# The third layer's experts: up products to SBUF, one root for two units, pairs unrolled

## The edit

It concerns `experts_norm` alone, and its call, which hands it `x` as spare memory.

- The loop is gone: all 32 units are written out, in the same order of experts and slots. The work is ordered by pairs of units.
- `up` has two banks in place of four. DVE moves each up product with its bias into SBUF (`move`, tile `hidden`); six units' tiles are kept, four of them in `spare` and two in `more`. The product with the root (`normalise`) and Gelu work in place there.
- ACT squares the moved tile from SBUF. POOL adds the four squares of a unit (`sum_squares`, three sums).
- PE then makes the mean for two units at once (`variance`): four products of 32 columns, the first unit in rows 0 to 63 of `var`, the second in rows 64 to 127. Ln and Exp run once for the pair (`root`). PE spreads the two roots to all partitions (`broadcast`, `spread`, two banks), DVE multiplies from there.
- PE's order for pair p (units v and v+1): transposes and up products of v+2, variance of p, up products of v+3, down products of v-2, spread of p, down products of v-1.

The diff, with the removed lines (the function as printed above) left out:

```diff
+def experts_norm(nc, w, w1, b1c, w2, x_slots, y_slots, spare):
     M = 4
+    C = 32
     TPE = x_slots.shape[0] // (E8 * TILE)
+    NV = E8 * TPE
+    NP = NV // 2
+    HR = 6
     with ExitStack() as ctx:
         def sb(name, shape, dt=F32):
             return ctx.enter_context(nc.sbuf_tensor("xl_" + name, shape, dt))
+        up = ctx.enter_context(nc.psum_tensor("xl_up", [P, 2, TILE], F32))
         var = ctx.enter_context(nc.psum_tensor("xl_var", [P, TILE], F32))
         turn = ctx.enter_context(nc.psum_tensor("xl_turn", [P, TILE], F32))
+        spread = ctx.enter_context(nc.psum_tensor("xl_spread", [P, 2, TILE], F32))
         down = ctx.enter_context(nc.psum_tensor("xl_down", [P, 2, 4, P], F32))
         xg = sb("xg", [P, 4, 4, P])
         xf = sb("xf", [P, 2, TILE])
+        more = sb("more", [P, 2, M, TILE])
+        sq = sb("sq", [P, 2, M, TILE])
         lg = sb("lg", [P, TILE])
         ri = sb("ri", [P, TILE])
         yo = sb("yo", [P, 2, 4, P])
+        (block, turned, xf_ready, up_ready, moved, sq_ready, added, summed, var_ready, lg_ready, ri_ready, spread_ready, hn_ready,
+         hg_ready, down_ready, y_ready, *rings) = ctx.enter_context(phase(
+             nc, "turned xf_ready up_ready moved sq_ready added summed var_ready lg_ready ri_ready spread_ready hn_ready "
+             "hg_ready down_ready y_ready x_in0 x_in1 x_in2 x_in3 y_out0 y_out1"))
         x_in, y_out = rings[:4], rings[4:]
+        xs_v = x_slots.rearrange("(v p s) c -> v p (s c)", p=P, s=4)
+        ys_v = y_slots.rearrange("(v p s) c -> v p (s c)", p=P, s=4)
+        def expert(v):
+            return v % E8
+        def rows_at(v):
+            return v // E8 + v % E8 * TPE
+        def hidden(v, m):
+            k = v % HR
+            return spare[:, (k * M + m) * TILE:(k * M + m + 1) * TILE] if k < 4 else more[:, k - 4, m]
         @block.sync
         def _(sp):
+            for v in range(NV):
+                if v >= 4:
+                    sp.wait_ge(turned, v - 3)
+                sp.dma_start(xg[:, v % 4].rearrange("p s c -> p (s c)"), xs_v[rows_at(v)]).then_inc(x_in[v % 4], 16)
+        @block.tensor
+        def _(pe):
+            def turn_tile(v):
+                pe.wait_ge(x_in[v % 4], (v // 4 + 1) * 16)
+                if v:
+                    pe.wait_ge(xf_ready, v)
+                for s in range(4):
+                    mm = nc.tensor.transpose(turn[:, s * P:(s + 1) * P], xg[:, v % 4, s], w["eye"])
+                mm.then_inc(turned, 1)
+            def up_unit(v):
+                pe.wait_ge(xf_ready, v + 1)
+                for m in range(M):
+                    n, k = v * M + m, expert(v) * M + m
+                    if n >= 2:
+                        pe.wait_ge(moved, n - 1)
+                    nc.tensor.matmul(up[:, n % 2], w1[:, k * P:(k + 1) * P], xf[:, v % 2], start=True, stop=True).then_inc(up_ready, 1)
+            def variance(p):
+                pe.wait_ge(summed, 2 * p + 2)
+                if p:
+                    pe.wait_ge(lg_ready, p)
+                for q in range(4):
+                    mm = nc.tensor.matmul(var[q * C:(q + 1) * C], w["mean"][:, 0:C], sq[:, q // 2, 0], start=True, stop=True)
+                mm.then_inc(var_ready, 1)
+            def broadcast(p):
+                pe.wait_ge(ri_ready, p + 1)
+                if p:
+                    pe.wait_ge(hn_ready, p * 2 * M)
+                for j in range(2):
+                    at = slice(2 * j * C, (2 * j + 1) * C)
+                    mm = nc.tensor.matmul(spread[:, j], w["first"][at], ri[at], start=True, stop=True)
+                mm.then_inc(spread_ready, 1)
+            def down_unit(v):
+                pe.wait_ge(hg_ready, (v + 1) * M)
+                if v >= 2:
+                    pe.wait_ge(y_ready, v - 1)
+                for s in range(4):
+                    for m in range(M):
+                        mm = nc.tensor.matmul(down[:, v % 2, s], hidden(v, m)[:, s * P:(s + 1) * P], w2[:, expert(v) * M + m],
+                                              start=m == 0, stop=m == M - 1)
+                mm.then_inc(down_ready, 1)
+            turn_tile(0)
+            turn_tile(1)
+            up_unit(0)
+            turn_tile(2)
+            up_unit(1)
+            for p in range(NP):
+                v = 2 * p
+                if p + 1 < NP:
+                    turn_tile(v + 3)
+                    up_unit(v + 2)
+                variance(p)
+                if p + 2 < NP:
+                    turn_tile(v + 4)
+                if p + 1 < NP:
+                    up_unit(v + 3)
+                if p:
+                    down_unit(v - 2)
+                broadcast(p)
+                if p:
+                    down_unit(v - 1)
+            down_unit(NV - 2)
+            down_unit(NV - 1)
+        @block.scalar
+        def _(act):
+            def squares(v):
+                for m in range(M):
+                    act.wait_ge(moved, v * M + m + 1)
+                    if v >= 2:
+                        act.wait_ge(var_ready, v // 2)
+                    nc.scalar.activation(sq[:, v % 2, m], hidden(v, m), ACT.Square).then_inc(sq_ready, 1)
+            def root(p):
+                act.wait_ge(var_ready, p + 1)
+                if p:
+                    act.wait_ge(ri_ready, p)
+                nc.scalar.activation(lg[:], var[:], ACT.Ln, scale=0.25, bias=w["eps_col"]).then_inc(lg_ready, 1)
+                act.wait_ge(lg_ready, p + 1)
+                if p:
+                    act.wait_ge(spread_ready, p)
+                nc.scalar.activation(ri[:], lg[:], ACT.Exp, scale=-0.5).then_inc(ri_ready, 1)
+            def gelu(v):
+                for m in range(M):
+                    k = expert(v) * M + m
+                    act.wait_ge(hn_ready, v * M + m + 1)
+                    nc.scalar.activation(hidden(v, m), hidden(v, m), ACT.Gelu, scale=w["eg"][:, k:k + 1],
+                                         bias=w["eb"][:, k:k + 1]).then_inc(hg_ready, 1)
+            squares(0)
+            squares(1)
+            for p in range(NP):
+                if p:
+                    gelu(2 * p - 2)
+                    gelu(2 * p - 1)
+                root(p)
+                if p + 1 < NP:
+                    squares(2 * p + 2)
+                    squares(2 * p + 3)
+            gelu(NV - 2)
+            gelu(NV - 1)
         @block.gpsimd
         def _(pool):
+            G = nc.gpsimd
+            def sum_squares(v):
+                pool.wait_ge(sq_ready, v * M + 2)
+                G.tensor_tensor(sq[:, v % 2, 0], sq[:, v % 2, 0], sq[:, v % 2, 1], ALU.add).then_inc(added, 1)
+                pool.wait_ge(sq_ready, v * M + 4)
+                G.tensor_tensor(sq[:, v % 2, 2], sq[:, v % 2, 2], sq[:, v % 2, 3], ALU.add).then_inc(added, 1)
+                pool.wait_ge(added, 2 * v + 2)
+                G.tensor_tensor(sq[:, v % 2, 0], sq[:, v % 2, 0], sq[:, v % 2, 2], ALU.add).then_inc(summed, 1)
+            def store(v):
+                pool.wait_ge(y_ready, v + 1)
+                pool.dma_start(ys_v[rows_at(v)], yo[:, v % 2].rearrange("p s c -> p (s c)")).then_inc(y_out[v % 2], 16)
+            sum_squares(0)
+            sum_squares(1)
+            for p in range(NP):
+                if p + 1 < NP:
+                    sum_squares(2 * p + 2)
+                    sum_squares(2 * p + 3)
+                if p:
+                    store(2 * p - 2)
+                    store(2 * p - 1)
+            store(NV - 2)
+            store(NV - 1)
             for n in range(2):
+                pool.wait_ge(y_out[n], NV // 2 * 16)
         @block.vector
         def _(dve):
             V = nc.vector
+            def copy_x(v):
+                dve.wait_ge(turned, v + 1)
+                if v >= 2:
+                    dve.wait_ge(up_ready, (v - 1) * M)
+                V.tensor_copy(xf[:, v % 2], turn[:]).then_inc(xf_ready, 1)
+            def move(v):
+                if v >= HR:
+                    dve.wait_ge(down_ready, v - HR + 1)
+                for m in range(M):
+                    n, k = v * M + m, expert(v) * M + m
+                    dve.wait_ge(up_ready, n + 1)
+                    V.tensor_scalar(hidden(v, m), up[:, n % 2], b1c[:, k:k + 1], None, ALU.add).then_inc(moved, 1)
+            def normalise(v):
+                dve.wait_ge(spread_ready, v // 2 + 1)
+                for m in range(M):
+                    dve.wait_ge(moved, v * M + m + 1)
+                    dve.wait_ge(sq_ready, v * M + m + 1)
+                    V.tensor_tensor(hidden(v, m), hidden(v, m), spread[:, v % 2], ALU.mult).then_inc(hn_ready, 1)
+            def add_bias(v):
+                dve.wait_ge(down_ready, v + 1)
+                if v >= 2:
+                    dve.wait_ge(y_out[v % 2], v // 2 * 16)
+                e = expert(v)
+                V.tensor_tensor(yo[:, v % 2], down[:, v % 2],
+                                w["eb2"][:, e * P:(e + 1) * P].unsqueeze(1).broadcast_to([P, 4, P]), ALU.add).then_inc(y_ready, 1)
```

(68 more changed lines are left out.)

72 lines of the change are left out of this document (removed).

## The program it belongs to

```
N = 8192; d = 128; H = 512; E = 8; capacity = 2 * N // E      # 2048 slots an expert
tok_expert, tok_weight = top_k(softmax(x_flat @ W_gate), 1)
tok = x_flat[top_idx]                                          # [E, capacity, 128]
h = einsum('ecd,edh->ech', tok, W1) + b1                       # up: 128 -> 512
h = layernorm(h) * ln1_g + ln1_b                               # over the 512
h = gelu(h, approximate=False)
out_e = einsum('ech,ehd->ecd', h, W2) + b2                     # down: 512 -> 128
outputs.at[top_idx].add(out_e * weight)
```

## Baseline

| what | value |
|---|---|
| time, median of 3 runs | 5507.51 us |
| lowest, highest | 5494.4, 5513.38 us |
| the profiled execution: its time | 5508.38 us |
| its span, first to last instruction in the profile | 5506.7 us |
| PE, DVE, ACT, POOL busy over the span | 73%, 66%, 48%, 49% |
| mean granted clock of TensorE, as a share of full speed | 0.873 |

### One profiled run, no edit

How to read it: one execution, slowest core, us unless ns; L and a number is a source line. 1 busy time by engine, 2 the same in 40 slices (tenths; PEclk the granted TensorE clock), 3 DMA queues, 4 the chain that set the end, 5 groups by cost and what they waited for, 6 DMA issues and landing times. The chain is left out here.

```text
span 5506.7 us, 48888 instructions
## 1 busy us (share of the span) xinstructions
PE 4003.3 (73%) x13473; PEld 1872.1 (34%) x13536; DVE 3614.4 (66%) x5230; ACT 2619.4 (48%) x3950; POOL 2702.0 (49%) x2042
## 2 busy tenths in 40 slices
PE   4443557988538873788888778998886877777776
PEld 1111323753325541233333234554332322222222
DVE  5999665134312222699999874454434299999999
ACT  3433221343237761666666434444425555555554
POOL 2666355036030004599999731111002088888887
PEclk7777668999669985899999989999997999999999
DMA  1000311212211102344444323232001134444443
GB/s 45 8 8 8 136 35 43 69 58 85 109 48 40 36 27 64 108 154 154 154 154 155 126 73 50 39 43 33 1 32 73 58 131 133 138 139 137 135 135 104
DMA packets 160147, 451.31 MB, mean 82 GB/s; under 512 B 28311, under 2 KB 51673, under 8 KB 156209
## 3 DMA queue, kind: packets, MB, share of 16 engines
q1 hardware_dynamic: 141168, 396.48, 23.1%
q0 software_dynamic: 18752, 52.26, 2.8%
HBM read 367.84 MB, written 81.26 MB: 82 GB/s over the span
## 5 line engine op out<-in xcount | busy, mean ns | idle before, releaser
L1557 ACT ACTIVATE mb_h<-m_dt,m_a_neg 128x512 f32<-128x512 f32 x1024 | 665.0, 682 | 724.0 <-DVE m_hc L1710 549.0
L1421 PE MATMUL mb_y<-m_hc,m_diag_y 128*128 128x512 f32 x1024 | 549.7, 671 | 268.9 <-POOL m_hc L1637 154.2
L1701 DVE TENSOR_TENSOR_SCAN mb_h<-mb_h,m_u 128x1024 f32<-128x1024 f32 x320 | 734.1, 2294 | 10.8 <-DVE mb_h L1690 0.5
L1658 POOL TENSOR_TENSOR m_u<-m_bsb,m_dtx 128x1024 f32<-128x1024 f32 x256 | 596.3, 2360 | 21.4 <-DVE mb_h L1701 14.7
L1421 PE MATMUL mb_y<-m_hc,w_common 128*128 128x512 f32 x1024 | 495.2, 623 | 146.3 <-DVE m_hc L1710 86.3
L1658 POOL TENSOR_TENSOR m_u<-m_bsb,m_xs 128x1024 f32<-128x1024 f32 x256 | 598.3, 2358 | 0.0
L1637 POOL TENSOR_TENSOR m_hc<-m_hs,m_csb 128x1024 f32<-128x1024 f32 x192 | 452.0, 2354 | 156.3 <-DVE m_hs L1701 154.7
L1701 DVE TENSOR_TENSOR_SCAN m_hs<-mb_h,m_u 128x1024 f32<-128x1024 f32 x192 | 437.5, 2279 | 0.2 <-POOL m_u L1658 0.2
L1421 PEld LDWEIGHTS mb_y<-m_hc,m_diag_y 128*128 128x128 f32 x1024 | 196.2, 207 | 615.4 <-POOL m_hc L1637 220.8
L1710 DVE TENSOR_TENSOR m_hc<-mb_h,m_csb 128x1024 f32<-128x1024 f32 x320 | 391.7, 1224 | 6.1 <-issue 1.8
L2174 DVE TENSOR_REDUCE at_mx<-at_ps_s 128x4 f32<-128x512 f32 (+1 forms) x256 | 243.0, 957 | 228.0 <-PE at_ps_s L1988 227.8
(11 more groups left out here) (480 smaller groups left out, 8627.2 us busy)
## 6 DMA issues: line engine op xcount, KB each, us to landing
m_bsb<-bc_rows SPq DMA_DIRECT2D x256, 512.0 KB, 4.9
m_csb<-bc_rows SPq DMA_DIRECT2D x256, 512.0 KB, 4.0
at_q<-q_parts SPq DMA_DIRECT2D x144, 128.0 KB
kept_x<-r SPq DMA_DIRECT2D x2, 4096.0 KB, 12.5
x_slots<-r1zeros SPq DMA_DIRECT2D x8, 1024.0 KB, 10.7
xg_xg<-x_slots SPq DMA_DIRECT2D x32, 256.0 KB, 2.7
y_slots<-xg_yo POOLq DMA_DIRECT2D x32, 256.0 KB, 2.3
x_slots<-r2zeros SPq DMA_DIRECT2D x8, 1024.0 KB, 10.0
```

The costliest lines, as they stand in the source:

```text
L1421: mm = nc.tensor.matmul(ps_y[:, h], weight, hc[:, q % RING, s], start=False, stop=g == GROUPS - 1 and s == SG - 1)
L1557: ins = nc.scalar.activation(ps_h[:, q % 2, s], dt[:, i % 2, h], ACT.Exp, scale=a_neg[:, n:n + 1])
L1658: nc.gpsimd.tensor_tensor(u[:, q % RING], bsb[:, n % RING], dtx[:, i % 2, h].unsqueeze(1).broadcast_to([P, SG, TILE]), ALU.mult).then_inc( ...
L1701: V.tensor_tensor_scan(flat(to), flat(ps_h[:, q % 2]), flat(u[:, q % RING]), 0.0, ALU.mult, ALU.add).then_inc(h_ready, 1)
```

## Timing with the edit

The kernel now needs 2.4% less time.

The changed kernel takes 5376.7 us (median of 4 runs, 5370.82 to 5389.84) where the kernel before takes 5510.44 (median of 4, 5494.4 to 5523.26): a ratio of 0.9762, 95% interval 0.9729 to 0.9795. The prediction was 5378, range 5352 to 5425, faster. Its profiled execution took 5370.82 us, span 5369.2.

What follows compares the result with a forecast made beforehand. A chain across engines was taken to bound the old stage, PE's list with its waits the new: 24.5 + 18.3 + 249.6 + 25.2 = 317.6 instead of 447.2 us, 129.6 less, so 5378 us, range 5352 to 5425.

Steps and rivals of the forecast that it cites:

- first transposes to first spread: Start of the stage: transposes, copy and first up products at PEclk 0.50, the rest at full clock; 24.5 us.
- first to second spread: First period of the stage, with no down products of a preceding unit to run; 18.3 us.
- thirteen periods: Middle of the stage: thirteen spread-to-spread distances at 19.2 us a pair, 249.6 us.
- last-but-one spread to the end: End of the stage, no up products left, ACT's chain setting the pace until the last bias sum; 25.2 us.
- The clock drawn for one pair: One pair's PE list placed in time from spread to spread with the other engines' hand-overs: 18.9 us, taken as 19.2.
- The wait at the third up product of an even unit: PE waits there for DVE's first move, which stands behind eight products, a bias sum and a copy; 1.35 us.
- The slack of the root: Exp on ACT ends at 13.8, wanted by the spread at 18.9: 5 us early; POOL's sums 6 us early.
- a drop of PE's clock in the stage: Named beforehand as showing the prediction wrong; PE's clock was expected to stay near 1.0 in the stage.
- The signs: Expected in the profile: spreads 19 to 20 us apart, PE above 88% busy, three table loads a pair, variance 1.06.
- B: DVE's moves come early enough, PE has no up waits and runs its own sum: 17.4 us a pair, 5355; chance 0.10.
- C: POOL's sums, each twice as long, set the pace: 21.0 us a pair, 5405, or near 22.5, 5425; chance 0.17.
- D: Pairs do not overlap, DVE's in-order list putting all in series: 31.2 us a pair, 5560; chance 0.03 for a loss.

Runs made afterwards that it cites:

- PE sums: Changed kernel with POOL's sums taken out, PE adding the squares in 16 narrow products a pair instead of 4: 5417.3 us (one run), stage 350.2.
- three more sums: Changed kernel with three more POOL sums of 128x512 a pair, into scratch, ahead of the even unit's last sum: 5397.0 us (one run), stage 316.4.
- One reordering: Changed kernel with the odd unit's bias sum on DVE placed behind the next unit's four moves: 5371.3 us, ratio 0.9739 to before, period 18.19.
- the other: Changed kernel with the previous unit's down products placed between the second and third up product: 5356.7 us, ratio 0.9714 to before, period 17.33.
- without overlap: Changed kernel with every part kept but each engine's list in plain order, pair after pair: 5618.6 us (one run), stage 549.6, period 34.1.
- the first pair scaled later: Kernel with down products between up products, DVE also scaling the first pair after the following unit's moves: 5366.0 us (one run), stage 292.3.

## Review

### Why the prediction was right

Its terms against the trace of the changed kernel, in us:

| term | predicted | measured |
|---|---|---|
| first transposes to first spread | 24.5 | 22.6 (1593.92 to 1616.52) |
| first to second spread | 18.3 | 20.7 (to 1637.19) |
| thirteen periods | 249.6 | 243.8 (to 1881.03) |
| last-but-one spread to the end | 25.2 | 24.7 (to 1905.69) |
| sum | 317.6 | 311.8 |

The mechanism came as forecast. That the time, 5376.7, lies 1.3 us from the predicted 5378 is luck: the stage was missed by 5.8 us, and single runs of the changed kernel lie between 5371 and 5390.

*What bounds it.* The clock drawn for one pair gave 18.9 and was raised to 19.2, on the ground that unseen hand-overs can only add; the trace has 18.79, so this raise, 13 x 0.3 = 3.9, is most of the 5.8 us between prediction and stage. That PE's list, with what it waits for at `up`, is the pace is shown three times: work added to it comes out one for one (PE sums), work added to POOL does not change the period (three more sums), and with its waits removed the period is its own sum (17.33).

*The queues.* The wait at the third up product of an even unit was put at 1.35 us; PE stands still 0.91 for it, and its weight load 1.73. One reordering took 0.60 off the period, the other 1.46, down to the sum of PE's list. The slack of the root (5 us predicted, 5.1 in the trace) and of the sums (6 and 6.2) was right. The room on ACT is smaller than the root's slack, 3.4 us, because ACT's own list is 15.3 long; the prediction had that sum.

*The costs.* Variance 1.06 as in the earlier trace rows, spread 1.06 to its successor (1.14 taken), the move 0.75 (0.74 taken). POOL's sums took 1.26 to 1.29 each, beside a DVE that is busy 71% of the time. The Trainium skill's page SBUF — State Buffer (Who interferes with whom) states that a DVE instruction with at most one SBUF input, outside the 2-port modes, does not contend with GpSimd; the trace agrees, as no sum is longer than 1.29 and no product with the spread longer than 0.69.

*The mis-sized term.* The first period, 18.3 predicted and 20.7 measured. The step that failed is "without a down(-1): 18.3": the missing down products leave PE with nothing to do for 3.9 us, and the clock of the next products was taken as full. The wait itself was about right: the prediction's clock has the third product 8.25 after a spread, so some 7.6 without the bias sum that is missing there, and the trace has 7.35 (1616.52 to 1623.87). From there on the lower clock added 1.80 at the four up instructions and 0.78 at the variance, 2.6 us, more than the whole 2.4 by which the term was short. The prediction named a drop of PE's clock in the stage as a sign of being wrong; it came, past the start in this one period.

*The signs.* PE was busy 94% (above 88 said), with three table loads a pair, the variance at 1.06 and, in the middle of the stage, no wait for the Exp or POOL. The spreads, 18.79 apart, and the wait of 0.91 lie a little below what was said (19 to 20, and 1 to 1.5).

*The rivals.* B's 17.4 us a pair exists, but needs another order of PE's list. C did not occur, a sum stayed at 1.27; its price was about twice too high, as doubling the number of sums costs 1 us a pair and not 1.8 to 2.1. D, the loss without overlap, was made as an experiment and is real. At 34.1 us a pair it is larger than its 31.2: the clock adds 4.1 that D's sum did not count, and the rest of that sum was some 1 us too long.

Where the 135.4 us came from, taken in this order: the loop turns 31.3 (shown), then the other parts together, 66, which no run here takes apart, and last POOL's sums in PE's place, 38.5 (shown). That these parts gain only with the overlap is shown; what one root for two units and the move to SBUF are worth each is not.

### What to carry to other kernels

Write down each engine's list for one period, add up what each does, and then place the list of the fullest engine on a clock with the others' hand-overs beside it: here this gave 18.9 for a period of 18.79, and the busy sums alone would have missed the 1.5 us that PE waits for a two-bank buffer. Work that leaves the fullest engine paid in full here; work given to one with slack left the period alone until the slack was gone, though it lengthened the start, and doses of extra work showed where that is. Where the fullest engine waits for a buffer, put other work of its own list into the gap: here that took the whole wait away (more buffers were not tried). And where the fullest engine is PE, a wait can cost twice, once for itself and once by the clock of what follows.

### What the runs showed of the hardware

- PE's granted clock can fall after short idle times, and the next products then take up to twice as long: after 3.93 us of standing still, four up instructions took 3.78 instead of 1.98 at a clock of 0.51; with waits of 4.18, 2.75 and 3.75 us in a pair the mean clock of the stretch was 0.75. In the kernel without overlap this cost 4.1 us of every 34.1.
- The length of the last wait alone does not tell whether it falls: behind the same 1.98 or 1.99 us ahead of the last spread, the down products took 3.84 in both traces of the changed kernel, 5.47 with the down products between the up products, 6.37 with the bias sum later and 6.43 with the first pair scaled later.
- With PE never idle the clock stayed at 1.00 over 160 us.
- POOL's sums of 128x512 in a row, without a wait between them, follow each other every 1.24 us (three in 3.73).
